# A gather of edge rows: every fourth unit straight into the first edge pass, the others staged in rounds of six groups

## The edit

With units numbered 4j to 4j+3, the last unit of each four (groups 8j+6 and 8j+7, for j from 0 to 23) is gathered into a new buffer `a_direct` with two slots, from which TensorE reads it; it is neither stored in `a_edges` nor loaded. `a_direct` lies where `z` lay, so its gathers wait until the stage of degrees is over. The other groups go through `gat`, now with six slots: 22 rounds of six groups (132 groups) first, then 16 late groups (`LATE`), one behind each of the first 16 direct units. `a_in` has three slots instead of four. SyncE no longer waits for a store before it passes on; GpSimd waits for the store itself.

```diff
+SLOTS = 6
+ROUNDS = 22
+LATE = [(8 * j + s) for j in (22, 23) for s in range(SLOTS)] + [8 * 24 + s for s in range(4)]
...
-        gat = sb("gat", [P, 4, 2 * GE], f16)
+        gat = sb("gat", [P, SLOTS, 2 * GE], f16)
...
-        a_in = sb("a_in", [P, 4, UE // P, 2, P], f16)
+        a_in = sb("a_in", [P, 3, UE // P, 2, P], f16)
...
+        at[0] = z_at
+        a_direct = sb("a_direct", [P, 2, UE // P * 2 * P], f16)
...
-            with sp.Fori(0, NG // 4) as i:
-                for s in range(4):
+            with sp.Fori(0, ROUNDS) as i:
+                for s in range(SLOTS):
                     for half in range(2):
-                        sp.wait_ge(gathered[2 * s + half], 32 * i + 32)
-                    sp.dma_start(a_edges[ds(4 * i + s, 1)].rearrange("o p e -> (o p) e"),
+                        sp.wait_ge(gathered[half], 32 * SLOTS * i + 32 * (s + 1))
+                    sp.dma_start(a_edges[ds(8 * i + s, 1)].rearrange("o p e -> (o p) e"),
                                  gat[:, s, :]).then_inc(a_staged[s], 16)
-                    if s:
-                        sp.wait_ge(a_staged[s - 1], 16 * i + 16)
-                        sp.sem_inc(gat_free[s - 1], 1)
-                sp.wait_ge(a_staged[3], 16 * i + 16)
-                sp.sem_inc(gat_free[3], 1)
+            for n, group in enumerate(LATE):
+                s = n % SLOTS
+                for half in range(2):
+                    sp.wait_ge(gathered[half], 32 * (SLOTS * ROUNDS + n + 1))
+                sp.dma_start(a_edges[group], gat[:, s, :]).then_inc(a_staged[s], 16)
...
-            gather(0, True)
-            with pool.Fori(0, 20) as i:
-                gather(i + 1, True, S["one_ready"], 19 * i + (PAIR0 + 4), (0, 5, 10, 14))
-            with pool.Fori(11, 16) as i:
-                gather(i + 10, True, S["window_done"], 6 * i, (0, 1, 3, 4))
-            with pool.Fori(26, NG // 4 - 1) as i:
-                gather(i, True)
-            gather(NG // 4 - 1, False)
+            gather(0)
+            with pool.Fori(0, 13) as i:
+                gather(i + 1, S["one_ready"], 28 * i + (PAIR0 + 4), (0, 5, 10, 14, 19, 23))
+            with pool.Fori(11, 14) as i:
+                gather(i + 3, S["window_done"], 9 * i + -33, (0, 2, 3, 5, 6, 8))
+            with pool.Fori(17, ROUNDS - 1) as i:
+                gather(i)
+            gather(ROUNDS - 1, next_group=SLOTS)
+            for e in ("act", "dve", "pe"):
+                pool.wait_ge(done[e], 3)
+
+            order = []
+            for j in range(NU // 4):
+                order += [(j, 0), (j, 1)]
+                if j < len(LATE):
+                    order.append((None, j))
...
+            landings = [(gathered[half], 32 * SLOTS * ROUNDS) for half in range(2)]
+            for n, (j, m) in enumerate(order):
+                s = n % SLOTS
+                if n + 1 < len(order):
+                    take_rows(group_of(n + 1), (n + 1) % SLOTS)
+                if j is None:
+                    slot, uses = m % SLOTS, ROUNDS + m // SLOTS
+                    pool.wait_ge(a_staged[slot], 16 * uses)
+                    landed, count = gathered, 32 * (SLOTS * ROUNDS + m + 1)
+                else:
+                    if m == 0:
+                        after(pool, direct_gathered[1], 64 * j)
+                        after(pool, S["h1_psum"], 4 * (j - 1))
+                    landed, count = direct_gathered, 64 * j + 32 * (m + 1)
+                pool.wait_ge(S["row_sb"], SLOTS * ROUNDS + n + 1)
+                for k in range(4):
+                    if k % 2 == 0:
+                        pool.wait_ge(*landings[-2])
+                        landings.append((landed[k // 2], count))
...
+                    fetch_rows(to, s, k, landed[k // 2])
...
-                for n in (2 * s, 2 * s + 1):
-                    act.wait_ge(a_staged[n], 16 * i + 16)
-                act.dma_start(a_in[:, 2 * q + s, :, :, :].rearrange("p (o k) m f -> p o (k m f)", o=2),
-                              a_edges[ds(4 * i + 2 * s, 2)].rearrange("o p e -> p o e")
-                              ).then_inc(a_loaded[2 * q + s], 16)
+                if not (q and s):
+                    for n in (4 * q + 2 * s, 4 * q + 2 * s + 1):
+                        act.wait_ge(a_staged[n], 16 * j + 16)
+                    act.dma_start(a_in[:, 2 * q + s, :, :, :].rearrange("p (o k) m f -> p o (k m f)", o=2),
+                                  a_edges[ds(4 * i + 2 * s, 2)].rearrange("o p e -> p o e")
+                                  ).then_inc(a_loaded[2 * q + s], 16)
...
-                pe.wait_ge(a_loaded[2 * q + s], 16 * j + 16)
+                if q and s:
+                    for half in range(2):
+                        pe.wait_ge(direct_gathered[half], 64 * j + 64)
+                else:
+                    pe.wait_ge(a_loaded[2 * q + s], 16 * j + 16)
```

More of the change, by code:

```diff
@@ L71 @@
 ROWS = 4
+SLOTS = 6
+ROUNDS = 22
+LATE = [(8 * j + s) for j in (22, 23) for s in range(SLOTS)] + [8 * 24 + s for s in range(4)]
+assert NG == 196 and LATE[-1] == NG - 1
 def gnn(nc, ins, out):
@@ L185, in gnn @@
         b_parts = sb("b_parts", [P, 2, NP], f16)
-        gat = sb("gat", [P, 4, 2 * GE], f16)
-        gidx = sb("gidx", [P, 4, 4], i32)
+        gat = sb("gat", [P, SLOTS, 2 * GE], f16)
+        gidx = sb("gidx", [P, SLOTS, 4], i32)
         after_gather = at[0]
@@ L306, in gnn @@
         S = {n: sem(n) for n in names}
[L307 to L310, removed]
+        gathered = [sem(f"gathered{half}") for half in range(2)]
+        direct_gathered = [sem(f"direct_gathered{half}") for half in range(2)]
+        a_staged = [sem(f"a_staged{s}") for s in range(SLOTS)]
+        a_loaded = [sem(f"a_loaded{s}") for s in range(3)]
         dst_loaded = [sem(f"dst_loaded{s}") for s in range(4)]
@@ L676, in _, with take_rows, fetch_rows @@
                 stage_skip("pool", pool)
[L678 to L682, removed]
+            def take_rows(group, s):
+                g.tensor_copy(gidx[:, s, :], src_i[:, ds(4 * group, 4)]).then_inc(S["row_sb"], 1)
+            def fetch_rows(to, s, k, landed):
+                g.indirect_dma_start(to, None, a_table, bass.IndirectOffsetOnAxis(ap=gidx[:, s, k:k + 1], axis=0)
+                                     ).then_inc(landed, 16)
@@ L683, in gather @@
+            def gather(i, counted=None, least=0, spread=(0,) * SLOTS, next_group=None):
+                first = isinstance(i, int) and i == 0
+                for s in range(SLOTS):
                     if counted is not None:
                         hold("pool", pool, counted, least + spread[s])
[L685 to L689, removed]
@@ L690, in gather @@
-                    hold("pool", pool, S["row_sb"], 4 * i + s + 1)
-                    for k in range(4):
[L692 to L696, removed]
@@ L698, in _ @@
-            take_rows(0, 0)
-            gather(0, True)
-            assert NPAIR > 19 * 19 + 18 and NWIN > 6 * 15 + 4
-            with pool.Fori(0, 20) as i:
-                gather(i + 1, True, S["one_ready"], 19 * i + (PAIR0 + 4), (0, 5, 10, 14))
-            with pool.Fori(11, 16) as i:
-                gather(i + 10, True, S["window_done"], 6 * i, (0, 1, 3, 4))
-            with pool.Fori(26, NG // 4 - 1) as i:
-                gather(i, True)
-            gather(NG // 4 - 1, False)
+                    if s < SLOTS - 1:
+                        take_rows(8 * i + (s + 1), s + 1)
+                    else:
+                        take_rows(next_group if next_group else 8 * i + 8, 0)
@@ new lines, in gather @@
+                    if not first:
+                        hold("pool", pool, a_staged[s], 16 * i)
+                    hold("pool", pool, S["row_sb"], SLOTS * i + (s + 1))
+                    for k in range(4):
+                        if k % 2 == 0 and not (first and s == 0):
+                            hold("pool", pool, gathered[k // 2], 32 * SLOTS * i + 32 * s)
+                        fetch_rows(gat[:, s, 2 * k * P:2 * (k + 1) * P], s, k, gathered[k // 2])
+            take_rows(0, 0)
+            gather(0)
@@ new lines, in _ @@
+            assert NPAIR > 28 * 12 + 4 + 23 and NWIN > 9 * 13 - 33 + 8
+            with pool.Fori(0, 13) as i:
[7 more added lines that the diff above has]
+                pool.wait_ge(done[e], 3)
@@ new lines, in _, with group_of @@
+            order = []
[3 more added lines that the diff above has]
+                    order.append((None, j))
+            def group_of(n):
+                j, m = order[n]
+                return LATE[m] if j is None else 8 * j + 6 + m
+            landings = [(gathered[half], 32 * SLOTS * ROUNDS) for half in range(2)]
[17 more added lines that the diff above has]
+                        landings.append((landed[k // 2], count))
+                    at_k = slice(2 * k * P, 2 * (k + 1) * P)
+                    if j is None:
+                        to = gat[:, slot, at_k]
+                    else:
```

(23 more changed lines are left out.)

## What the kernel has to compute

```python
edge_features = jnp.concatenate([x[src], x[dst]], axis=1)
h = edge_features @ W1.T + b1
h = jax.nn.relu(_batchnorm(h, g1, be1))
h = h @ W2.T + b2
edge_updates = jax.nn.relu(_batchnorm(h, g2, be2))
x_out = jax.ops.segment_sum(edge_updates, dst, num_segments=x.shape[0])
...
x = _layernorm(x + x_out, axis=-1)
```

## Baseline

| what | value |
|---|---|
| time, median of 3 | 4415.21 us (4413.34 to 4422.94) |
| the profiled execution | 4416.3 us, span 4414.6 us |
| TensorE busy | 3441.6 us (78%) |
| VectorE busy | 2867.2 us (65%) |
| ScalarE busy | 1420.6 us (32%) |
| GpSimd busy | 1074.6 us (24%) |
| mean DMA rate over the span | 160 GB/s |
| 784 gathers (L694), first and last start | 81.4 and 1531.0 us |
| matmuls on `a_in` (L1671), first and last start | 1055.4 and 1549.9 us |

### One profiled run, no edit

How to read it: one execution, slowest core, us unless ns; L and a number is a source line. 1 busy time by engine, 2 the same in 40 slices (tenths; PEclk the granted TensorE clock), 3 DMA queues, 4 the chain that set the end, 5 groups by cost and what they waited for, 6 DMA issues and landing times. The chain is left out here.

```text
span 4414.6 us, 86098 instructions
## 1 busy us (share of the span) xinstructions
PE 3441.6 (78%) x20257; PEld 1669.9 (38%) x20358; DVE 2867.2 (65%) x3882; ACT 1420.6 (32%) x1982; POOL 1074.6 (24%) x1131
## 2 busy tenths in 40 slices
PE   3776666547889578887988888589799959979994
PEld 1333222223444256666644444233322223332222
DVE  6888887575444155554121212699899969979994
ACT  2123344301222122222101111212188822119880
POOL 3887765575444512121000001000000000000000
PEclk8989998868999789999999999799899989989996
DMA  2345655638999656666656554511133341113331
GB/s 60 123 153 195 205 205 199 225 121 305 356 354 361 204 174 196 181 177 188 210 171 223 186 201 134 149 52 59 38 118 121 115 106 59 59 35 113 125 111 32
DMA packets 370115, 706.52 MB, mean 160 GB/s; under 512 B 134042, under 2 KB 221209, under 8 KB 369781
## 3 DMA queue, kind: packets, MB, share of 16 engines
q1 hardware_dynamic: 226138, 366.26, 25.8%
q10 hardware_dynamic: 118818, 287.94, 18.7%
q0 software_dynamic: 25088, 51.43, 4.5%
HBM read 459.94 MB, written 220.82 MB: 154 GB/s over the span
## 5 line engine op out<-in xcount | busy, mean ns | idle before, releaser
L694 POOL DMA_INDIRECT gat<-a_table,gidx x784 | 890.0, 1135 | 438.4 <-DMA gat<-a_table,gidx 253.3
L1464 DVE CUSTOM_DVE_ANT_0 masked<-psum,mask 128x1784 bf16<-128x1784 f32 (+1 forms) x400 | 689.4, 1785 | 95.8 <-ACT mask L1011 75.5
L1500 DVE SCALAR_TENSOR_TENSOR pw<-ex,c_full 128x1564 f32<-128x1564 f32 x400 | 680.8, 1781 | 49.1 <-ACT ex L1038 30.5
L1038 ACT ACTIVATE ex<-psum 128x782 f32<-128x782 f32 x800 | 609.7, 826 | 77.8 <-PE psum L1840 61.1
L1557 PE MATMUL psum<-one_src,one_dst 128*128 x1968 | 433.1, 360 | 242.8 <-ACT c_sum L798 109.1
L1200 DVE TENSOR_SCALAR one_src<-iota_sub,src_low 128x800 f16 x984 | 380.6, 428 | 127.2 <-PE psum L1557 92.9
L1815 PE MATMUL psum<-qp,kp 96*128 96x446 bf16 (+1 forms) x1400 | 343.8, 363 | 131.2 <-DVE mx L1464 61.8
L1609 PE MATMUL psum<-c_ring,hp 128*128 128x512 bf16 (+1 forms) x2064 | 408.5, 359 | 21.9 <-ACT y L987 13.1
L1820 PE MATMUL psum<-qp,kp 96*128 96x448 bf16 x1600 | 380.4, 362 | 0.0
L1849 PE MATMUL psum<-pw,vaug 128*32 128x391 f32 x3200 | 348.8, 508 | 29.9 <-DVE pw L1500 9.8
L1557 PEld LDWEIGHTS psum<-one_src,one_dst 128*128 x1968 | 192.6, 102 | 467.5 <-issue 388.9
(11 more groups left out here) (337 smaller groups left out, 3628.1 us busy)
## 6 DMA issues: line engine op xcount, KB each, us to landing
c_ring<-ct_parts SPq DMA_DIRECT2D x125, 800.0 KB, 4.4
c_full<-c_whole SPq DMA_DIRECT2D x80, 977.5 KB, 5.1
a_edges<-gat SPq DMA_DIRECT2D x196, 256.0 KB
a_in<-a_edges ACTq DMA_DIRECT2D x98, 512.0 KB, 5.9
r_edges<-r ACTq DMA_DIRECT2D x98, 512.0 KB, 7.0
r_in<-r_edges ACTq DMA_DIRECT2D x98, 512.0 KB, 3.7
c_whole<-c_sum ACTq DMA_DIRECT2D x100, 400.0 KB
mask<-ct_parts SPq DMA_DIRECT2D x50, 800.0 KB, 4.4
```

Of the source, the lines that this page charges most:

```text
L694: g.indirect_dma_start(gat[:, s, 2 * k * P:2 * (k + 1) * P], None, a_table, bass.IndirectOffsetOnAxis(ap=gidx[:, s, k:k + 1], axis=0)).the ...
L1038: a.activation(ex[:, step_slot(n // 2), (n % 2) * 2 * CW:(n % 2 + 1) * 2 * CW].rearrange("p (h t) -> p h t", h=2), psum[:, o:o + 2 * BANK] ...
L1464: v.tensor_tensor_reduce(out=masked[:, n % 2, 0:count * width].rearrange("p (c t) -> p c t", c=count), in0=psum[:, first * BANK:(first + c ...
L1500: v.scalar_tensor_tensor(pw[:, step_slot(k), :].rearrange("p (h t) -> p h t", h=HQ), ex[:, step_slot(k), :].rearrange("p (h t) -> p h t", ...
```

## Forecast, written ahead of the run

The prediction took gathers to bound the first 16 steps (326 us), TensorE and DMA the other 8.5 (136 us); with 8 us for start and end, 470 us against 500, 30 less: 4385 us, range 4345 to 4430.

## Timing with the edit

About level: a run takes 0.14% more time than it did.

The changed kernel takes 4421.63 us (median of 42 runs, 4410.06 to 4437.35), the kernel before 4415.15 us beside it (42 runs). The ratio is 1.0014, 95% interval 1.0007 to 1.0020: 0.14% slower. The two profiled executions both have a span of 4414.6 us, so the traces show why nothing was gained, and do not show the 6 us.

What follows compares the result with a forecast made beforehand.

Steps and rivals of the forecast that it cites:

- the price of a gather in the first 16 steps of four units: First edge pass, 12 gathers a step: about 1.7 us a gather, 20.4 us a step, 326 us in all.
- the start and end of the pass: First edge pass: 8 us for its start and end together, added to about 462 us to give 470.
- what bounds the pass: First edge pass before the change: full DMA engines from 1100 to 1400 us, then the gathers from about 1450 us.
- the saving of bandwidth: First edge pass: 25 MB less traffic; about 1.4 MB a unit against 1.55, so DMA alone would allow 4.0 us.
- the steps of eight: Rest of the first edge pass: 8.5 steps of 8 gathers, about 16 us each by TensorE and DMA, 136 us.
- GpSimd's idle time before the pass: Before the first edge pass: GpSimd idles "a little" until the degree stage ends; no time was given.
- The way to the other side: First edge pass: gathers stay at 2.2 us, 256 take 560 us, kernel near 4475 us; chance of slower 0.17.

## Review

### Why the prediction was wrong: the pace of the gathers was a cap on pairs in flight

The forecast was 4385 us, 30 us less than before, from 25 MB less traffic and an edge pass of 470 us. Measured was 4421.63 us against 4415.15, 0.14% more: inside the stated range of 4345 to 4430, but not faster. The steps that failed are the price of a gather in the first 16 steps of four units, which have 12 gathers each where the other eight have 8 (326 us put down, 344 measured), and the start and end of the pass (8 us put down, 16 measured for the end alone).

**The main cause.** In both kernels the first edge pass cannot end before GpSimd's gathers have, and these go at the pace of "at most two pairs in flight": from 1100 to 1400 us a pair landed 6.5 us after its issue before and 5.2 us after the change (medians of the waits), and four gathers are issued in 5 us. So GpSimd waited for landings some 4 us out of every 8.7 us before, and some 2.2 out of 7.2 after. The changed kernel takes traffic away but leaves this cap, and has 256 gathers to make inside the pass where the kernel before made about 235. With three pairs in flight, and one wait less, the changed kernel took 4345.33 us, 1.54% less than the kernel before; with that one wait taken out alone, 4409.73 us beside a kernel before of 4403.83, no clear gain over the changed kernel. The kernel before with nothing but a third pair took 4363.95 us beside the same 4403.83. So the third pair is the cause of the gain, and its absence the reason why the change brought none. The changed kernel with a third pair and that wait kept was not run, so how much of the 65 us needs both is open.

**Right: what bounds the pass, and the saving of bandwidth.** It was read that the DMA engines were full in the middle of the pass and the gathers slow at its end. The traffic did fall, but the DMA share went from 1.01 to 0.84 (1300 to 1400 us) instead of the units going faster: 56 units passed from 1100 to 1400 us, not 68. Less traffic made landings shorter, and a gather went from 2.2 to 1.8 us, but these steps make 12 gathers for four units where the kernel before made about 8; the rest of the saved bandwidth went idle.

**Wrong: the price of a gather in the steps of twelve.** The forecast set 1.7 us, 20.4 us a step and 326 us for 16 steps, from gathers of 1.5 us at a DMA share of 0.59 and 2.2 us when full; its own reading at a share of 0.79 was 1.8. The trace has 21.5 us a step, 1.79 us a gather, 344 us: 18 of the 30 us. Load does enter the price, through the landing. With two pairs in flight, four gathers take the issue of one pair and one landing: 2.2 + 6.5 = 8.7 us before and 2.2 + 5.2 = 7.4 us after, an estimate, where 8.7 and 7.2 us were measured. What the forecast lacked is the other factor, the number of pairs in flight: with three pairs and nearly full DMA a gather took 1.5 us. That the place in flight is paid for, and not the gather, was shown by leaving out two of the four gathers in most direct groups: the step fell only from 21.5 to 19.1 us.

**Right, with some luck: the steps of eight.** 8.5 steps of 16 us, 136 us in all, were forecast from TensorE and the DMA. There are eight, of 17 us, and the same sum. The reason holds in the main: from 1450 to 1500 us TensorE was busy 47.0 of 50 us at a DMA share of 0.94, and after 1400 us it waited only 9.8 us for direct rows. But GpSimd needs as long for such a step, which the forecast did not say: each begins by waiting for the last pair of the step before, and moving late groups into these steps gave 1.0003 of the time before, where spare time in them would have shown as a gain. Without that wait the gathers ended 10 us earlier but the pass only 1 us; TensorE was then busy 95.7 of the 100 us from 1450 to 1550. That both limits lie so close together is luck.

**Too small: start and end.** 8 us were put down for both. From the start of the last gather to that of the last ReLU alone there are 16 us. And the pass before was put at 500 us, where first matmul to last is 495. With the 18 us above, this makes up the 30.

**Named but not priced: GpSimd's idle time before the pass.** The forecast called it "a little". It is 37.9 us, because 132 staged groups were done at about 1016 us and the direct buffer is free only at 1054 us. Six more staged groups in that gap, instead of inside the pass, gave 4392.77 us, 0.48% less than before: a second loss of the change, about a third of what the third pair and the wait brought. It is not part of the missing 30 us, as the sum had all 256 gathers inside the pass. Each step without its late group was 4.6 us shorter, not the 7.2 of four gathers at 1.8.

**The way to the other side** that was named, gathers at 2.2 us and 4475 us, did not come: they took 1.87 us on average ((1533 - 1054) / 256). It did name the right engine.

**What the direct route is worth.** The kernel before with three pairs in flight took 4363.95 us, 0.84% less, and the changed kernel with three pairs 1.54% less. By the ratio of the two, 0.9846 / 0.9916 = 0.993, the direct rows bring about 0.7% once the cap is gone (the two were not run beside each other, so this has no interval). In that state the trace shows what the forecast had assumed from the start: DMA share 0.96, ScalarE waiting 191.9 us in 300 for its stores, 4.2 us a unit.

**Open.** The 6 us by which the changed kernel is slower are not found: both profiled spans are 4414.6 us, and the edge pass is 3 us shorter by first to last ReLU. In these two executions the second edge pass ends 5 us earlier too (its last matmul on `u` starts at 2084.2 us against 2089.5), and that lead is gone by 3200 us. Why a pair of 64 KB gathers lands only after 5 to 7 us was not tried either. Nor were the six slots of `gat` and the three slots of `a_in` tried by themselves.

The Trainium skill, page "DMA: Bandwidth & Descriptors", section "Anatomy of one DMA — SWDGE (gpsimd) path", fits a GpSimd DMA as 2.0 us plus its bytes at 436 GB/s; an estimate from it for 64 KB is 2.15 us. The traces differ: a pair of such gathers landed 5.2 to 6.5 us (medians) after its second was issued, beside the pass's other traffic, and the measurement decides. The same page, section "Why a DMA increments its semaphore by 16 and not by 1", asks for one semaphore for each slot in flight, because the later DMA's increments can fill the count that is waited for on behalf of the earlier one. No run here shows that; it is why the version with three pairs has a semaphore for each direct pair.

### What to carry to other kernels

When a producer of many small transfers is idle on a steady beat, "waiting for DMA", compare its issue time with the time to landing: what is in flight, over the time to issue and land it, is a rate. A saving of bandwidth raised it here only by way of a shorter landing (from 2.2 to 1.8 us a gather), while one more pair in flight brought 1.5 us. Before taking traffic off a pass, see whether its stock runs dry at the end; if it does, the supplier sets the end, and a change that also gives the supplier more to do inside the pass gives the gain back. A rate read at a given DMA share holds for the depth in flight at which it was read: near a share of 1.00 a gather took 2.2 us with two pairs and 1.45 with three.

### What the runs showed of the hardware

- From 1100 to 1400 us a pair of 64 KB indirect gathers landed 6.5 us (median of 36 waits) after its second gather was issued, at DMA shares of 1.00 to 1.01, and 5.2 us (median of 48 waits) at shares of 0.79 to 0.84; GpSimd issues one every 1.25 us (0.95 us busy and 0.30 us between).
- With a third pair the gathers of the kernel before went from 46 in 100 us to 138 in 200 us although the DMA share already was 1.00: 1.45 us each, and the rate rose from 355 to 370 GB/s and more (1100 to 1300 us).
- TensorE's granted clock followed its waits: 1.00 (2.4 GHz) with full DMA before, 0.88 from 1200 to 1300 us in the changed kernel with TensorE busy 75 of 100 us, and 1.00 again with three pairs and 90 of 100.
